# One gather tile in ninety-six moved from GpSimd to row loads on SyncE, the stores of sums moved to ScalarE, and node chunks spread wider, in a two-layer graph network

## What was changed

Four things change.

- Of every 24 quads, up to the end of the wide chunks, the last tile of one quad (the fourth of the 24) is not gathered by GpSimd. SyncE loads that tile's 128 rows into `aid_rows`, one row by one DMA with the row number in a register, six or seven rows behind each of the 20 other quads; ScalarE copies them to the gather buffer's place, and VectorE waits for that copy (`s.aided`). This takes place 12 times in a layer.
- ScalarE instead of SyncE reads the window's base and issues the two stores of each quad's sums (`store`); SyncE keeps the wait for the earlier store.
- The nodes' chunks 0 to 6 are spread over 24 quads each, from quad 124 on; chunks 7 to 14 keep 12 quads.
- At the end of the first layer most of the work on the last chunks moves from the last quads to behind them, in another order and with banks of its own. The wait for the zeroing of the accumulator's tail and the load order at the start change too, and GpSimd no longer drains at the phase barrier.

```diff
-FIRST = 208
 LOOPED = 14
+WIDE = 7
+WIDE_FIRST = 124
+FIRST = WIDE_FIRST + 2 * STEPS * WIDE - STEPS * WIDE
+AID = 2 * STEPS
+AIDED = 3
+AIDS = WIDE + (WIDE_FIRST - QT) // AID
+AID_FIRST = (QT + AID + AIDED + 1) * QT - 1
...
         def phase_barrier(eng, dma_only=False):
-            eng.drain().then_inc(phase_end, 1)
+            if dma_only:
+                eng.sem_inc(phase_end, 1)
+            else:
+                eng.drain().then_inc(phase_end, 1)
...
             for j in range(QT):
-                step(0, j)
+                step(0, j, 0, QT)
                 early(j)
-            with eng.Fori(1, FIRST // QT) as it:
-                for j in range(QT):
-                    step(it, j)
+            for j in range(AID):
+                aid_step(1, 0, j)
+                aid(0, j)
+            with eng.Fori(1, AIDS - WIDE) as g:
+                for j in range(AID):
+                    aid_step(1 + g * (AID // QT), g, j)
+                    aid(g, j)
+
+            def wide_steps(c):
+                g = c + (AIDS - WIDE)
+                for j in range(AID):
+                    aid_step(1 + g * (AID // QT), g, j)
+                    aid(g, j)
+                    if j % 2 == 0:
+                        hook(c, j // 2)
...
-            steps_of(0)
-            with eng.Fori(1, LOOPED) as c:
+            wide_steps(0)
+            with eng.Fori(1, WIDE) as c:
+                wide_steps(c)
+            steps_of(WIDE)
+            with eng.Fori(WIDE + 1, LOOPED) as c:
                 steps_of(c)
...
# SyncE
+            def early(j):
+                if l == 0 and j == QT - 1:
+                    for g in range(AIDS):
+                        at = AID_FIRST + g * AID * QT
+                        sp.dma_start(aid_src[:, g, :], t["src_pt"][:, at:at + 1].rearrange("p a -> a p"),
+                                     allow_slow_non_contiguous=True).then_inc(aid_loaded, 16)
+                    sp.wait_ge(aid_loaded, 16 * AIDS)
+
-            def step(it, j):
+            def step(it, j, aided, gathers):
...
-                base = sp.value_load(base_i[0:1, bass.ds(k, 1)], min_val=0, max_val=N - 1)
-                sp.wait_ge(s.evac, k + 1)
-                settle(sp)
                 wait(sp, s.rows_out, 32 * k)
                 settle(sp)
-                for h in range(2):
-                    sp.dma_start(acc[l][bass.ds(base, WIN), h * LOW:(h + 1) * LOW],
-                                 flush[h * HALF:h * HALF + WIN, b, :]).then_inc(s.rows_out, 16)
+            def aid(g, j):
+                if j < QT or isinstance(g, int) and g == AIDS:
+                    return
+                p0, p1 = ((j - n) * P // (AID - QT) for n in (QT, QT - 1))
+                rows = nc.values_load_multi_w_load_instructions(
+                    aid_src[0:1, bass.ds(g, 1), p0:p1].rearrange("a g p -> a (g p)"), engines=(sp.engine,),
+                    skip_runtime_bounds_check_because="node numbers of the graph")[1]
+                for p, row in zip(range(p0, p1), rows):
+                    sp.dma_start(aid_rows[p:p + 1, :], table[l][bass.ds(row, 1), :]).then_inc(s.aid_in, 16)
...
# GpSimd
-                for q in range(tiles_in(it, j)):
+                for q in range(tiles_in(it, j) - (not isinstance(aided, int) or aided > 0)):
                     pool.indirect_dma_start(gath[:, QT * j + q, :], None, table[l],
...
# ScalarE
+            def store(k, b):
+                base = act.value_load(base_i[0:1, bass.ds(k, 1)], min_val=0, max_val=N - 1)
+                act.wait_ge(s.evac, k + 1)
+                settle(act)
+                wait(act, s.rows_out, 32 * k)
+                settle(act)
+                for h in range(2):
+                    act.dma_start(acc[l][bass.ds(base, WIN), h * LOW:(h + 1) * LOW],
+                                  flush[h * HALF:h * HALF + WIN, b, :]).then_inc(s.rows_out, 16)
...
                 if j == 0:
                     carry_copy(it)
+                if not (isinstance(it, int) and k == 0):
+                    store(k - 1, (j - 1) % 2)
...
+            def aid(g, j):
+                if j != 1 or isinstance(g, int) and g == 0:
+                    return
+                act.wait_ge(s.aid_in, 16 * P * g)
+                act.wait_ge(s.msg, AID * g + QT)
+                nc.scalar.activation(gath[:, QT * QT - 1, :], aid_rows[:, :], ACT.Copy).then_inc(s.aided, 1)
...
# VectorE
-                dve.wait_ge(s.gathered[j], 16 * QT * it + 16 * n)
+                dve.wait_ge(s.gathered[j], 16 * gathers - 16 * (QT - n))
+                wait(dve, s.aided, aided)
...
# TensorE, last chunks of the first layer
             def late(j):
                 if l == 0:
-                    if j == LATE + 1:
+                    if j == LATE + 4:
                         pe.wait_ge(s.mid_in, IN_INC * (PEN + 1))
                         pe.wait_ge(s.pre, at)
                         turns(PEN, 0)
-                    elif j == LATE + 2:
-                        lin(PEN, 0)
-                    elif j == LATE + 3:
-                        pe.wait_ge(s.pre, at + 1)
-                        turns(PEN, 1)
-                    elif j == LATE + 4:
-                        lin(PEN, 1)
-                    elif j == LATE + 5:
-                        pe.wait_ge(s.pre, at + 2)
-                        xturn(LOOPED, CH)
-                    elif j == LATE + 6:
-                        rows(LOOPED, CH)
...
             def last():
                 if l == 0:
-                    pe.wait_ge(s.tab, PEN)
-                    xturn(PEN, 2)
-                    rows(PEN, 2)
+                    lin(PEN, 0)
+                    xturn(LOOPED, CH)
+                    turns(PEN, 1)
+                    rows(LOOPED, CH)
+                    lin(PEN, 1)
...
```

More of the change, by code:

```diff
@@ L47 @@
 STEPS = 12
-FIRST = 208
 LOOPED = 14
+WIDE = 7
+WIDE_FIRST = 124
+FIRST = WIDE_FIRST + 2 * STEPS * WIDE - STEPS * WIDE
 LEFT = NQ - FIRST - STEPS * LOOPED
 LATE = 8
+AID = 2 * STEPS
+AIDED = 3
+AIDS = WIDE + (WIDE_FIRST - QT) // AID
+AID_FIRST = (QT + AID + AIDED + 1) * QT - 1
 PEN, END = LOOPED + 1, LOOPED + 2
 BANK = 7
-assert ACC + S0 == 4 * P and STEPS < LEFT and FIRST % QT == 0 and TRASH >= N and N + WIN < NPAD and HT <= P
+assert ACC + S0 == 4 * P and STEPS < LEFT and FIRST % QT == 0 and (WIDE_FIRST - QT) % AID == 0 and AIDED == QT - 1 and TRASH >= N and N + WIN < NPAD and HT <= P
 assert CH * (LOOPED + 1) + 4 == TILES and NC == END + 1 and CH * (SETS - 1) + 1 == TILES
@@ L132, in program @@
         attr = sb("attr_sb", [2 * V0, 2, QT * P])
+        root_first = sb("root_first", [P, 1])
+        aid_src = sb("aid_src", [1, AIDS, P], I32)
+        aid_rows = sb("aid_rows", [P, FEAT])
         lim = sb("lim", [P, 8])
@@ L224, in program @@
         src_loaded = sem("src_loaded")
+        aid_loaded = sem("aid_loaded")
         src_rest = sem("src_rest")
@@ L248, in program, with phase_barrier @@
         phases = {}
-        def phase_barrier(eng):
+        def phase_barrier(eng, dma_only=False):
             phases[eng] = phases.get(eng, 0) + 1
-            eng.drain().then_inc(phase_end, 1)
+            if dma_only:
+                eng.sem_inc(phase_end, 1)
+            else:
+                eng.drain().then_inc(phase_end, 1)
             eng.wait_ge(phase_end, 5 * phases[eng])
@@ L296, in edge_sems @@
             s.added = sem(f"l{l}_added")
+            s.aided = sem(f"l{l}_aided")
+            s.aid_in = sem(f"l{l}_aid_in")
             s.start = s.rows_out
@@ L338, in program, with quads, gathers, aid_step @@
         v = nc.vector
-        def quads(eng, step, hook, late, early=lambda j: None):
+        def quads(eng, step, hook, late, early=lambda j: None, aid=lambda g, j: None):
+            def gathers(it, j, aids):
+                return QT * it + QT - (aids if j == AIDED else 0)
+            def aid_step(it0, g, j):
+                it = it0 + j // QT
+                step(it, j % QT, g if j == AIDED else 0, (AID - (j % QT == AIDED)) * g + QT * (j // QT + 2))
             for j in range(QT):
-                step(0, j)
+                step(0, j, 0, QT)
                 early(j)
-            with eng.Fori(1, FIRST // QT) as it:
-                for j in range(QT):
-                    step(it, j)
+            for j in range(AID):
[12 more added lines that the diff above has]
+                        hook(c, j // 2)
             def steps_of(c):
                 for j in range(STEPS):
-                    step(FIRST // QT + c * (STEPS // QT) + j // QT, j % QT)
-                    hook(c, j)
-            steps_of(0)
-            with eng.Fori(1, LOOPED) as c:
+                    it = FIRST // QT + c * (STEPS // QT) + j // QT
+                    last_aid = isinstance(c, int) and j <= AIDED
+                    step(it, j % QT, AIDS if last_aid and j == AIDED else 0, gathers(it, j % QT, AIDS))
+                    if last_aid:
+                        aid(AIDS, j)
+                    hook(c, j)
+            wide_steps(0)
```

(87 more changed lines are left out.)

## The program it belongs to

```python
h = silu(edge_features @ W_fc1 / sqrt(NEF))
w = h @ W_fc2 / sqrt(RN)                         # 192 weights for each edge
e0, e1 = h0[edge_src], h1[edge_src]              # the gathers
m0a = w0 * e0 * y0
m0b = w3 * einsum('eui,ei->eu', e1, y1) / sqrt(3.0)
m1a = (w1 * e0)[:, :, None] * y1[:, None, :]
m1b = w2[:, :, None] * (e1 * y0[:, :, None])
ns = segment_sum(concat([m0a, m0b]), edge_dst, N)
nv = segment_sum(concat([m1a, m1b]), edge_dst, N)
...
x = layernorm(x + layer0(x, ...))
x = layernorm(x + layer1(x, ...))
```

## Baseline

| | |
|---|---|
| time, median of 3 runs (lowest to highest) | 4015.85 us (4013.63 to 4019.36) |
| profiled execution: its own time / its span | 4020.58 us / 4018.7 us |
| TensorE matmul, busy | 3416.8 us (85%) |
| GpSimd, busy | 2970.0 us (74%) |
| VectorE, busy | 2533.9 us (63%) |
| ScalarE, busy | 951.7 us (24%) |
| DMA, mean over the span | 100 GB/s |
| chain that ended last, largest shares | POOL 42%, issue 25%, PE 22%, DMA 5% |
| mean granted clock of TensorE, share of full speed | 0.948 |

### One profiled run, no edit

The page is one execution under the profiler, slowest core; times in us unless marked ns, Lnnn a source line. Parts: engine busy times, 40 slices in busy tenths (PEclk is TensorE's granted clock), DMA queues, the critical chain, the costliest instruction groups (busy, mean ns, idle before and its releaser), DMA issues.

```text
span 4018.7 us, 131881 instructions
## 1 busy us (share of the span) xinstructions
PE 3416.8 (85%) x44688; PEld 2648.7 (66%) x44688; DVE 2533.9 (63%) x7141; ACT 951.7 (24%) x2801; POOL 2970.0 (74%) x3149
## 2 busy tenths in 40 slices
PE   7888888888899999999967777777777888888887
PEld 6666666666677777777756655555556666666666
DVE  5666666666566666666546655556665777766766
ACT  2222222222133332332321111111111222222222
POOL 6777777777777777777657777777777777777775
PEclk8999999999999999999978899999989998998998
DMA  6333333333334444434323333333333334333333
GB/s 203 89 88 88 88 87 87 88 87 88 99 104 119 115 108 118 117 106 118 103 79 86 86 86 86 86 86 86 86 86 96 106 104 109 106 102 109 108 100 97
DMA packets 323639, 400.91 MB, mean 100 GB/s; under 512 B 100794, under 2 KB 264142, under 8 KB 323294
## 3 DMA queue, kind: packets, MB, share of 16 engines
q0 software_dynamic: 151376, 260.30, 24.6%
q1 hardware_dynamic: 171712, 139.33, 12.1%
q10 hardware_dynamic: 462, 0.15, 0.0%
HBM read 315.02 MB, written 82.80 MB: 99 GB/s over the span
## 4 chain that ended last, share of the span: by engine, by line
POOL 42%; issue 25%; PE 22%; DMA 5%; DVE 4%; ACT 1%; POOLq 1%; SPq 0%; DVEq 0%; ACTq 0%
POOL work L676 42%; PE ps L743 9%; PE ps L704 4%; DMA work<-table,work 4%; PE ps L749 2%; PE ps L1118 1%; PE ps L690 1%; PE ps L1099 1%; DVE work L831 1%; PE ps L1115 1%; DVE work L827 1%; PE ps L1120 1%; DVE work L852 1%; DMA work<-x_t 1%; DVE work L829 1%
## 5 line engine op out<-in xcount | busy, mean ns | idle before, releaser
L676 POOL DMA_INDIRECT work<-table,work x3126 | 2956.6, 946 | 1002.6 <-issue 928.2
L743 PE MATMUL ps<-work 128*48 128x96 f32 (+3 forms) x31260 | 1578.2, 256 | 539.6 <-DVE work L831 530.9
L743 PEld LDWEIGHTS ps<-work 128*48 128x48 f32 x31260 | 1500.9, 130 | 742.0 <-issue 625.1
L852 DVE SCALAR_TENSOR_TENSOR work<-ps,dst_win,y_all 128x192 f32<-128x192 f32 x3126 | 1085.3, 409 | 433.6 <-PE ps L704 417.4
L704 PEld LDWEIGHTS ps<-w2s,work 100*128 100x128 f32 (+1 forms) x6256 | 758.5, 192 | 350.4 <-issue 346.7
L704 PE MATMUL ps<-w2s,work 100*128 100x192 f32 (+1 forms) x6256 | 985.5, 349 | 1.1 <-ACT work L698 1.1
L826 DVE TENSOR_TENSOR work<-ps,work 128x256 f32<-128x256 f32 (+1 forms) x782 | 329.1, 421 | 945.7 <-DMA work<-table,work 945.0
L787 ACT ACTIVATE work<-ps 128x224 f32<-128x224 f32 x782 | 278.7, 356 | 2026.7 <-PE ps L749 1933.9
L749 PE MATMUL ps<-work 112*48 112x224 f32 x3120 | 581.9, 373 | 0.0
L698 ACT ACTIVATE work<-ps 100x512 f32<-100x512 f32 (+1 forms) x782 | 382.3, 489 | 221.5 <-PE ps L690 188.3
L827 DVE TENSOR_TENSOR work<-ps,work 128x384 f32<-128x384 f32 (+1 forms) x782 | 428.0, 547 | 0.0
(11 more groups left out here) (119 smaller groups left out, 898.7 us busy)
## 6 DMA issues: line engine op xcount, KB each, us to landing
acc<-work SPq DMA_DIRECT2D x1564, 42.0 KB
work<-table,work POOLq DMA_INDIRECT x3126
work<-acc SPq DMA_DIRECT2D x30, 672.0 KB
attr_sb<-attr SPq DMA_DIRECT2D x392, 24.0 KB
attr_sb<-attr SPq DMA_DIRECT2D x392, 16.0 KB
table<-x_all POOLq DMA_DIRECT2D x16, 240.0 KB, 4.3
x_all<-x_rows SPq DMA_DIRECT2D x15, 240.0 KB
table<-work SPq DMA_DIRECT2D x15, 240.0 KB
```

The lines of the kernel that those rows point to most:

```text
L676: pool.indirect_dma_start(gath[:, QT * j + q, :], None, table[l], bass.IndirectOffsetOnAxis(ap=src_i[:, j // 2, QT * (j % 2) + q:QT * (j % ...
L743: ins = nc.tensor.matmul(ps_acc[h * HALF:h * HALF + WIN, c:c + w], onehot[:, b, q, a * WIN:(a + 1) * WIN], m, start=q == 0 and c == 0, sto ...
L852: v.scalar_tensor_tensor(onehot[:, b, q, :].rearrange("p (a w) -> p a w", a=4), ps_iota[b].unsqueeze(1).to_broadcast([P, 4, WIN]), dst_win ...
```

## On the chip

New time over old: 0.9964, so close to no change.

The changed kernel takes 4001.28 us (median of 8 runs, 3997.09 to 4009.57) against 4015.62 us (8 runs, 4012.69 to 4019.48): a ratio of 0.9964, 95% interval 0.9955 to 0.9974. It is faster, by 14.3 us where 34.6 us were forecast; 4001.28 us lies within the range that was stated, 3966 to 4004 us, near its upper end. The profiled execution has a span of 4000.7 us, 18.0 us less than before.

A forecast was written before the change was run, and what follows sets the result against it. GpSimd's gathers were taken to bound the kernel, 3911 us of 4018.7 us. 4015.85 - 30 (gathers) - 4 (pause near the first layer's end) - 1 (between the layers) = 3981 us, range 3966 to 4004 us.

The forecast's parts named there:

- the pause between the layers: GpSimd's 37.96 us pause between the layers: expected to change by no more than about 4 us either way, counted 1 us less.
- ScalarE, 60.7 us busy in 300 us, has room for the stores: On ScalarE: the stores of sums moved there from SyncE fit beside its work; no time was added for them.
- The 30 us of the gathers: On GpSimd: 12 gathers fewer in each layer, 24 x 1.251 = 30.0 us off the chain that bounds the kernel.
- the row loads are no limit on SyncE: On SyncE: 128 row loads at an estimated 0.44 us each need 56 us, within about 119 us available.
- The feared 1.1 us a row: Rival on SyncE: 141 us instead of 120 us per 24 quads, TensorE and GpSimd wait, about 4510 us; slower overall 0.07.
- the 5.10 us pause near the first layer's end: GpSimd's pause near the first layer's end: emptier last quads should spare most of it, say 4 us.

## Review

### Why the prediction was right in its direction and wrong in its size

The forecast was 3981 us: 30 us from 24 gathers less, 4 us from a pause near the first layer's end, 1 us between the layers. Measured: 4001.28 us, 14.3 us less than before instead of 34.6.

**The main cause.** GpSimd waits for the numbers of the rows that it is to gather, which ScalarE copies for two quads at a time, because the change puts each store of sums ahead of that copy in ScalarE's order. With only the order of copy and store turned round, everything else as changed, the kernel took 3982.07 us: 19.2 us of the missing 20.3 us came back. In the changed kernel 1.36 us of waiting stood ahead of nearly every copy (463.8 us in 341 times), with the copy first 3.5 us in 3 times in all; and GpSimd's waits beyond its pace of 1.25 us fell from 25.7 to 10.4 us (6.6 us in the kernel before, 4.8 us of them one pause near the first layer's end). That 3982.07 us is so close to the forecast is partly luck: in that kernel's profile the pause between the layers is 10.6 us shorter than before where 1 us was counted, and the first gather comes 2.7 us earlier, which makes up for waits that the sum had at nothing (10.4 us against 1.8 us without the pause near the first layer's end).

**The step that failed** was "ScalarE, 60.7 us busy in 300 us, has room for the stores". Room there was; but ScalarE's instructions stand in one order, and the sum asked only whether ScalarE had time, not what stands behind the store there. The sum priced the wait of the copies, and GpSimd's wait for them, at nothing. The busy share cannot show them, since register reads, waits and issues of transfers are not counted in it. The program order in the diff does: `store` ahead of `rows_copy`.

**A step that was missing**: the loop body grew from 4 quads (or 12 with the nodes' work) to 24, and this was not priced. At the two turns looked at TensorE waited 2.8 and 3.9 us for its first instruction (16 such waits, 52.3 us, in the whole span), and then ran 38 matmuls in 3.2 to 3.3 us instead of 1.80 us, at a granted clock of 0.62 in the 8 us shown (1.00 ahead of it), so that all that hangs on its sums came late. With the two loops written out the kernel took 3988.35 us, 12.9 us less than the changed kernel, and none of the 16 waits was left. The Trainium skill ("Runtime: NRT & Kernel Launch", section "Instruction fetch mechanics") says that code is fetched ahead in sequence only, that a taken branch to a target outside the current 2-page window must wait for a fetch, and that TensorE's instruction memory holds 2048 instructions, in blocks of 256. By an estimate, a quad has 44688 / 782 = 57 matmuls and as many weight loads, so 12 quads are some 1370 of TensorE's instructions and 24 quads some 2740, on either side of the Trainium skill's 2048 but both above two blocks of 256. This case fits the 2048 and not the two blocks: from 1250 to 1900 us, where the kernel before turns its loop of 12 quads, its instruction queues moved no packet, and the changed kernel's loop of 24 quads loads code all along (5.54 MB on q8 in all, 0.82 MB before). The amount alone does not cost: written out, the kernel loaded 5.00 MB without the waits.

**In the kernel before, neither was enough alone.** With nothing but a 24-quad loop it took 4016.38 us, no change (0.9986 to 1.0006), although TensorE waited at its turns; with nothing but the stores on ScalarE it took 4020.75 us, 4.1 us more (1.0000 to 1.0019), although 1.34 us of waiting stood ahead of nearly each copy. The row numbers are ready some way ahead: in the traces a copy ended 7.2 us (median) before GpSimd was through with the gathers ahead (0.30 us of issue counted in) in the kernel before, 6.4 us with the 24-quad loop alone, 5.8 us with the stores alone, 5.0 us in the changed kernel and 6.2 us there with the copy first. Either delay alone mostly fitted into that lead (GpSimd's waits beyond its pace were 4.9 and 9.0 us). In the changed kernel each leaves waits even without the other: 15.0 us with the loops written out, 10.4 us with the copy first, 25.7 us with both delays. Taking away one removed 10.7 us of these waits and taking away the other 15.3 us, together 26.0 us of 25.7, so the 13 us and the 19 us overlap at least in part and are not to be added; the changed kernel without either delay was not run, and neither was the kernel before with the long loop and the stores on ScalarE together.

**The 30 us of the gathers** were right on GpSimd and wrong for the kernel. With GpSimd gathering all tiles in the changed kernel it took 4019.14 us, 17.9 us more and not 30.0: GpSimd's waits beyond its pace were 13.8 us there and 25.7 us with 24 gathers fewer. That a GpSimd with less to do runs into the late row numbers more fits this, and ScalarE waited only 0.8 us in all for the loaded rows; but the row loads went together with the skipped gathers, so it is not shown apart from them.

**Right**: the row loads are no limit on SyncE. The issue of one took 0.228 us there by the trace's median; seven in a row took 2.74 us, 0.39 us each, and twelve in two groups, with the pause between them, 6.65 us, 0.55 us each, where 0.44 us was estimated. 128 of them are then 50 to 71 us, and fit into 119 us. The feared 1.1 us a row did not come. ScalarE waited 0.8 us in all for rows, so it was not the row loads that held its copies of the row numbers up. That holds only for the place that the change gave them: with the tile taken eight quads later the rows did come late, ScalarE waited 69.5 us for them, and the kernel took 4024.28 us.

**Mis-sized the other way**: the pause between the layers shrank by 7.0 us (37.96 to 30.92 us), not by 1, and the first gather came 2.6 us earlier, which was not forecast; the 5.10 us pause near the first layer's end went, where 4 us was expected. Without these gains the shortfall would have been larger.

**Open**: with the copy first, 10.4 us of waits remain; 5.7 us of them are five waits (at 552, 912, 1150, 1270 and 1390 us), each some 10 us behind a turn of the long loop. With the loops written out, and so without turns, 15.0 us remain; 8.5 us of them are five waits (at 802, 923, 1044, 1283 and 1403 us), each some 20 us behind the loads of a wide chunk in the first layer. The trace shows there (timeline)

```profile
911.98 0.42 DVE L902 TENSOR_TENSOR work<-ps,work 128x256 f32<-128x256 f32 x1 [5.58 <-DMA work<-table,work]
...
913.80 3.28 PE L799 MATMUL ps<-work 128*48 128x160 f32 x38 [3.76 <-DVE work L907]
...
923.44 0.94 POOL L732 DMA_INDIRECT work<-table,work  x1 [2.84 <-ACT work L830]
```

a gather that lands late, just behind the loads of a chunk, then TensorE at its lower clock (granted 0.50 from 913 to 918 us, 1.2 GHz, and 1.00 in the 8 us ahead). That the chunk's loads hold up the gather was read from this, not tried.

### What to carry to other kernels

Before work is moved to an engine with a low busy share, look at what stands behind it in that engine's order and which engine waits for that: a cheap copy behind a store with waits can hold up the engine that sets the pace. A lead between engines can hide a delay that shows once something else has used the lead up: test edits together as well as alone. A longer loop body can have a price at each turn, in the wait for code and in the slower matmuls behind it; look for instruction packets where the loop turns, and for waits ahead of the first instruction of a turn.

### What the runs showed of the hardware

- A turn of the loop over 24 quads made TensorE wait 2.8 us (at 545 us) and 3.9 us (at 2411 us) ahead of its first instruction, 52.3 us in 16 turns; with the same loops written out these waits were gone, though 5.00 MB of code were still loaded instead of 5.54. In the kernel before, where the loop of 12 quads runs, the instruction queues moved no packet at all from 1250 to 1900 us.
- The wait of 3.9 us was followed by a granted clock of 0.62 over 8 us, with 38 matmuls in 3.28 us instead of 1.80 us.
- A load of one 640-byte row with its number in a register took 0.228 us to issue on SyncE, 0.39 us each in a row of seven and 0.55 us each in twelve with a pause between two groups; 128 of them, by an estimate 50 to 71 us of SyncE, stood in for one gather of 1.25 us on GpSimd.
